# The last shared groups of a decoder layer: order of normalisation, loads by tile, and one weighted addition moved

### What is the reference?

```python
x = layernorm(x + dilated_attention(x))
x = layernorm(x + long_convolution(ctx, ctx, x, ssm_kernel, D))
# mixture of experts: 16 experts of width 256, top 2, and one shared expert of width 512
for e in range(N_EXPERTS):
    h = silu(flat @ Wu[e]) * (flat @ Wg[e])
    out = out + combine[:, e:e + 1] * (h @ Wd[e])
out = out + silu(flat @ Su[0]) * (flat @ Sg[0]) @ Sd[0]
x = layernorm(x + out)
```

### What does the change do?

In the last groups, a late tile is normalised in the down stage of its own group instead of in the up stage of the next group; on ScalarE these normalisations are put between the rounding steps (`tile_high`) of the next group's transposed tiles. Rows are loaded tile by tile (256 KB) as each tile's output has been stored, instead of a group at a time. In the stage of the sorted tiles, the eight base tiles and group 3's rows, which were all issued in one step, are issued one per step. On VectorE the first weighted addition of the late tile goes between the hidden product and the subtraction that follows ScalarE's rounding, the second behind it, and the early tile's two follow after that.

```diff
-    PER = -(-EARLY // (AFTER - 1))
+    PER = EARLY // 4
...
-        judged += [early_tile(k, j) for j in range(SC) if early_tile(k, j) is not None]
-        judged += [late_tile(k, j) for j in range(GT)]
-        for j in range(SC):
-            finished += [late_tile(k - 1, j)] if k > 1 else []
-            finished += [early_tile(k, j - 1)] if j and early_tile(k, j - 1) is not None else []
-        finished += [early_tile(k, SC - 1)] if early_tile(k, SC - 1) is not None else []
-    finished += [late_tile(AFTER, j) for j in range(GT)]
+        finished += early_tiles(k) + [late_tile(k, j) for j in range(GT)]
+    judged = finished
...
+            def load_tile(t):
+                g, j = t // GT, t % GT
+                sp.dma_start(m_x[:, g % 2, j], x2r[t * P:(t + 1) * P]).then_inc(m_xs[g % 2], 16)
+
             def load_group(g):
-                sp.dma_start(m_x[:, g % 2], group_rows(x2r, g)).then_inc(m_xs[g % 2], 16)
+                for j in range(GT):
+                    load_tile(g * GT + j)
...
-                    for i in range(OR):
-                        load_base(i)
-                    if BEFORE % 2:
-                        load_group(BEFORE)
-
-            pipelined(sp, NX, XR, [(load_sorted, 0), (store_sorted, 5), (load_bases, 6)])
+                if isinstance(t, int) and t < OR:
+                    load_base(t)
+                elif isinstance(t, int) and t < OR + GT:
+                    load_tile(BEFORE * GT + t - OR)
+
+            pipelined(sp, NX, XR, [(load_sorted, 0), (store_sorted, 5), (load_bases, 8)], unrolled=5)
...
-                if t >= EARLY and t % GT == GT - 1 and t // GT + 2 < GROUPS:
-                    load_group(t // GT + 2)
+                if t >= EARLY and t + 2 * GT < NT:
+                    load_tile(t + 2 * GT)
...
             for k in range(1, AFTER + 1):
+                g = BEFORE + k - 1
                 for j in range(SC):
-                    silu(BEFORE + k - 1, j)
-                    if k > 1:
-                        normalise_out(late_tile(k - 1, j))
+                    silu(g, j)
                     if j and early_tile(k, j - 1) is not None:
                         normalise_out(early_tile(k, j - 1))
                 if early_tile(k, SC - 1) is not None:
                     normalise_out(early_tile(k, SC - 1))
-                if k < AFTER:
-                    group_high(BEFORE + k)
-            for j in range(GT):
-                normalise_out(late_tile(AFTER, j))
+                for j in range(GT):
+                    if k < AFTER:
+                        if j == 0:
+                            tile_high(g + 1, 0)
+                            tile_high(g + 1, 1)
+                        if j < GT - 2:
+                            tile_high(g + 1, j + 2)
+                    normalise_out(late_tile(k, j))
...
                 for j in range(SC):
-                    hidden(g, j)
+                    hidden_product(g, j)
+                    add_expert(late_tile(k, j), 0)
+                    group_hidden_low(g, j)
+                    add_expert(late_tile(k, j), 1)
                     i = early_tile(k, j)
-                    combine([late_tile(k, j)] + ([i] if i is not None else []))
                     if i is not None:
+                        add_expert(i, 0)
+                        add_expert(i, 1)
                         statistics(i, o_b[:, i % OR], o_a2, gathered.index(i) + 1)
```

More of the change, by code:

```diff
@@ L29, in hold, with pipelined @@
     eng.sem_inc(passed, 1)
-def pipelined(eng, n, ring, steps):
+def pipelined(eng, n, ring, steps, unrolled=0):
     deepest = max(lag for _, lag in steps)
-    first = max(1, -(-deepest // ring))
+    first = max(1, -(-deepest // ring), unrolled)
     for k in range(first * ring):
@@ L98, in early_tile, with early_tiles @@
         i = (k - 1) * PER + j
-        return i if j < PER and k < AFTER and i < EARLY else None
+        return i if j < PER and i < EARLY else None
     def late_tile(k, j):
         return (BEFORE + k - 1) * GT + j
-    gathered, judged, finished = [], [], []
+    def early_tiles(k):
+        return [early_tile(k, j) for j in range(SC) if early_tile(k, j) is not None]
+    gathered, finished = [], []
     for k in range(1, AFTER + 1):
@@ L107, in decoder_layer @@
             gathered += [late_tile(k, j)] + ([early_tile(k, j)] if early_tile(k, j) is not None else [])
-        judged += [early_tile(k, j) for j in range(SC) if early_tile(k, j) is not None]
-        judged += [late_tile(k, j) for j in range(GT)]
-        for j in range(SC):
-            finished += [late_tile(k - 1, j)] if k > 1 else []
-            finished += [early_tile(k, j - 1)] if j and early_tile(k, j - 1) is not None else []
-        finished += [early_tile(k, SC - 1)] if early_tile(k, SC - 1) is not None else []
-    finished += [late_tile(AFTER, j) for j in range(GT)]
-    assert sorted(gathered) == sorted(judged) == sorted(finished) == list(range(NT))
+        finished += early_tiles(k) + [late_tile(k, j) for j in range(GT)]
+    judged = finished
+    assert sorted(gathered) == sorted(finished) == list(range(NT))
     x_rows = x.rearrange("b n d -> (b n) d")
@@ L258, in decoder_layer @@
         assert GT == XR
-        e_y = m_x[:, 0]
+        e_y = m_x[:, (BEFORE + 1) % 2]
         e_h = m_h[:, :, 0:F]
@@ L513, in load_bases @@
                         sp.wait_ge(m_sto[g % 2], (g // 2 + 1) * 16)
-                    for i in range(OR):
-                        load_base(i)
-                    if BEFORE % 2:
-                        load_group(BEFORE)
-            pipelined(sp, NX, XR, [(load_sorted, 0), (store_sorted, 5), (load_bases, 6)])
+                if isinstance(t, int) and t < OR:
[3 more added lines that the diff above has]
+            pipelined(sp, NX, XR, [(load_sorted, 0), (store_sorted, 5), (load_bases, 8)], unrolled=5)
             for u in range(XR):
                 sp.wait_ge(e_sto[u], 16 * len(range(u, NX, XR)))
-            for g in range(BEFORE + BEFORE % 2, BEFORE + 2):
-                load_group(g)
+            load_group(BEFORE + 1)
             for n, t in enumerate(finished):
@@ L671, in tile_T @@
                 if j == 0:
-                    pe.wait_ge(m_xs[g % 2], (g // 2 + 1) * 16)
+                    pe.wait_ge(m_xs[g % 2], (g // 2 + 1) * 16 * GT)
                     wait(pe, m_ug, g * SC)
@@ L888, in shared_high, with tile_high @@
                                          ).then_inc(m_wh, 1)
+            def tile_high(g, j):
+                act.wait_ge(m_xT, g * GT + (j + 1))
+                nc.scalar.activation(m_xTh[:, :, j * P:(j + 1) * P],
+                                     ps[:, j % 2, :].rearrange("p (c t) -> p c t", c=NC), ACT.Copy
+                                     ).then_inc(m_xThd, 1)
             def group_high(g):
                 for j in range(GT):
[L892 to L895, removed]
+                    tile_high(g, j)
             def silu(g, j):
@@ L948, in copy_result @@
                     for g in range(BEFORE - 2, BEFORE):
-                        if g % 2 == 0:
-                            act.wait_ge(m_sto[0], (g // 2 + 1) * 16)
+                        if g % 2 == (BEFORE + 1) % 2:
+                            act.wait_ge(m_sto[g % 2], (g // 2 + 1) * 16)
                 act.wait_ge(e_yp, t + 1)
@@ L1216, in tile_low, with hidden_product @@
                     m_xTh[:, :, cols]).then_inc(m_xTld, 1)
-            def hidden(g, j):
+            def hidden_product(g, j):
                 dve.wait_ge(m_sd, g * SC + (j + 1))
@@ L1221, in hidden, with group_hidden_low @@
                                         ).then_inc(m_hd, 1)
+            def group_hidden_low(g, j):
                 dve.wait_ge(m_hh, g * SC + (j + 1))
@@ L1224, in hidden @@
                                         ).then_inc(m_hl, 1)
+            def hidden(g, j):
+                hidden_product(g, j)
+                group_hidden_low(g, j)
             def add_shared(g, j):
@@ L1289, in _, with add_expert @@
             pipelined(dve, NX, XR, [(sorted_low, 0), (sorted_hidden, 1), (hidden_low, 2)])
[L1292 to L1296, removed]
+            def add_expert(t, k):
+                x, q = m_x[:, t // GT % 2, t % GT] if t >= EARLY else o_b[:, t % OR], gathered.index(t)
+                if k == 0:
                     if t < EARLY:
@@ L1299, in combine @@
                     dve.wait_ge(o_in[q % OR], (q // OR + 1) * 16 * TOPK)
[L1300 to L1303, removed]
+                else:
                     dve.wait_ge(o_a1, q + 1)
-                    nc.vector.scalar_tensor_tensor(x, o_g[:, q % OR, 1], r_w[:, 1, t:t + 1], x, ALU.mult, ALU.add
-                                                   ).then_inc(o_a2, 1)
+                nc.vector.scalar_tensor_tensor(x, o_g[:, q % OR, k], r_w[:, k, t:t + 1], x, ALU.mult, ALU.add
+                                               ).then_inc(o_a2 if k else o_a1, 1)
             def statistics(t, x, done, count):
```

### What did one profiled run look like?

The page is one execution under the profiler, slowest core; times in us unless marked ns, Lnnn a source line. Parts: engine busy times, 40 slices in busy tenths (PEclk is TensorE's granted clock), DMA queues, the critical chain, the costliest instruction groups (busy, mean ns, idle before and its releaser), DMA issues.

```text
span 1336.9 us, 26588 instructions
## 1 busy us (share of the span) xinstructions
PE 1165.6 (87%) x8496; PEld 1023.2 (77%) x8497; DVE 695.9 (52%) x2067; ACT 456.8 (34%) x774; POOL 789.5 (59%) x583
## 2 busy tenths in 40 slices
PE   6875899999998999799857999999999996684876
PEld 5664899999998998577645888888888874574665
DVE  5882777768777776664311332233333244544634
ACT  3884333433333342321112333333333322212312
POOL 6899888886887862027794645865653045514300
PEclk9996999999999999699978999999999997887988
DMA  8896465564655642629866455554543255515312
GB/s 288 272 294 178 95 196 161 149 201 136 164 162 172 160 134 102 240 94 336 317 233 254 153 170 187 204 198 163 195 166 110 95 183 164 163 58 180 87 54 57
DMA packets 100424, 231.35 MB, mean 173 GB/s; under 512 B 10896, under 2 KB 10896, under 8 KB 97792
## 3 DMA queue, kind: packets, MB, share of 16 engines
q1 hardware_dynamic: 87520, 168.60, 41.0%
q0 software_dynamic: 12832, 61.88, 13.5%
HBM read 143.50 MB, written 86.93 MB: 172 GB/s over the span
## 4 chain that ended last, share of the span: by engine, by line
PE 66%; POOL 13%; issue 7%; DMA 6%; DVE 5%; ACT 2%; SPq 1%; POOLq 0%; DVEq 0%; ACTq 0%
PE ps L755 24%; PE ps L627 19%; PE ps L641 5%; POOL sorted_rows L1443 5%; PE ps L705 4%; POOL o_g L1493 4%; PE ps L692 3%; PE ps L745 3%; DMA m_x<-x_rows 2%; PE ps L585 2%; PE ps L614 2%; POOL a_diag L1363 2%; POOL n_rstd L1374 1%; PE ps L737 1%; DMA e_x<-sorted_rows 1%
## 5 line engine op out<-in xcount | busy, mean ns | idle before, releaser
L627 PE MATMUL ps<-c_kvh,c_gh 128*128 128x256 f32 (+1 forms) x640 | 201.6, 315 | 9.6 <-DVE c_za L1067 9.5
L755 PE MATMUL ps<-e_ws,e_xTh 128*128 x632 | 206.2, 408 | 2.0 <-DVE e_xTl L1037 1.2
L1410 POOL TENSOR_TENSOR c_kvl<-c_kv,c_kvh 128x2304 fp32r<-128x2304 f32 x32 | 165.4, 5167 | 71.7 <-ACT c_kvh L833 69.9
L627 PE MATMUL ps<-c_kvh,c_gl 128*128 128x256 f32 (+1 forms) x640 | 190.8, 298 | 0.0
L627 PE MATMUL ps<-c_kvl,c_gh 128*128 128x256 f32 (+1 forms) x640 | 190.6, 298 | 0.0
L1456 POOL TENSOR_TENSOR e_ws<-e_w,one 128x3072 fp32r<-128x3072 f32 x17 | 90.1, 5302 | 126.8 <-PE ps L755 126.5
L692 PE MATMUL ps<-m_xTh,e_ws 128*128 128x512 f32 x512 | 161.1, 393 | 3.0 <-DVE m_xTl L1037 3.0
L755 PEld LDWEIGHTS ps<-e_ws,e_xTh 128*128 128x128 f32 x632 | 114.8, 192 | 23.7 <-issue 2.8
L627 PEld LDWEIGHTS ps<-c_kvh,c_gh 128*128 128x128 f32 x640 | 122.5, 191 | 12.2 <-DVE c_za L1067 6.5
L1037 DVE TENSOR_TENSOR e_xTl<-ps,e_xTh 128x512 fp32r<-128x512 f32 x79 | 54.7, 692 | 145.7 <-ACT e_xTh L929 145.5
L1048 DVE TENSOR_TENSOR c_zb<-ps,c_qT 128x160 f32<-128x160 f32 (+2 forms) x384 | 70.5, 239 | 113.3 <-PE ps L627 89.3
(11 more groups left out here) (169 smaller groups left out, 2444.5 us busy)
## 6 DMA issues: line engine op xcount, KB each, us to landing
e_w<-in_weights POOLq DMA_DIRECT2D x18, 1536.0 KB, 7.2
sorted_rows<-zeros SPq DMA_DIRECT2D x16, 1280.0 KB, 8.3
e_x<-sorted_rows SPq DMA_DIRECT2D x79, 256.0 KB, 2.7
sorted_results<-m_x SPq DMA_DIRECT2D x79, 256.0 KB, 2.0
c_kT<-in_ctx SPq DMA_DIRECT2D x32, 384.0 KB, 7.3
a_xT<-in_x_segments_columns SPq DMA_DIRECT2D x32, 256.0 KB, 4.3
a_x<-in_x_segments SPq DMA_DIRECT2D x32, 256.0 KB
x_reversed<-a_x SPq DMA_DIRECT2D x64, 128.0 KB, 3.5
```

What stands on the lines that cost most here:

```text
L627: last = nc.tensor.matmul(acc, a[:, u % 4, g], b[:, u % 2, m, lo:hi], start=(n == 0), stop=(n == 3 * (NC - c) - 1))
L755: last = nc.tensor.matmul(bank, a[:, c * P:(c + 1) * P], b, start=(n == 0), stop=(n == 3 * rows - 1))
L1410: nc.gpsimd.tensor_tensor(c_kvl[:, u % 2], c_kv[:, u % 2], c_kvh[:, u % 2].bitcast(F32), ALU.subtract).then_inc(c_kvld, 1)
```

### How long did it take before?

| | us |
|---|---|
| median of 3 runs | 1343.63 (1337.91 to 1346.91) |
| the profiled execution | 1338.52, span 1336.9 |
| TensorE busy in the span | 1165.6 (87%) |
| VectorE, ScalarE, GpSimd busy | 695.9, 456.8, 789.5 |
| mean granted TensorE clock | 0.941 |

### Faster or slower?

The kernel now needs 3.8% less time.

| | before | after |
|---|---|---|
| median, us | 1344.79 (4 runs, 1337.91 to 1346.91) | 1291.71 (4 runs, 1291.56 to 1294.94) |
| ratio | | 0.962, 95% interval 0.9581 to 0.9658 |
| the profiled execution's span, us | 1336.9 | 1289.8 |
| TensorE busy, us | 1165.6 | 1164.2 |
| mean granted TensorE clock | 0.941 | 0.956 |

The work is the same to about 1 us; what went is time in which TensorE stood. The first fence is the timeline of SyncE's queue and of TensorE's transposes in the stage of sorted tiles, after; it answers to the earlier trace rows.

A forecast was written before the change was run, and what follows sets the result against it. The prediction took TensorE to bound the kernel, idle for loads where the change acts. It summed 9 us (sorted stage) and 32 us (last groups) to 41 us, 1343.6 - 41 = 1302 us, range 1289 to 1318.

The forecast's parts named there:

- some 30 us ahead: Last groups, k = 2, 3 and 4: with normalisation in the down stage, rows lie ready some 30 us ahead, ending TensorE's wait.
- 9 us in the stage of sorted tiles: Sorted stage: one load per step should take away TensorE's 7.93 us stand and the slower matmuls afterwards, 9 us.
- It isn't all gained: GpSimd paces the early tiles: Last groups: GpSimd takes about 7 us per early tile; ScalarE rounds the next group's tiles only behind that.
- the earlier weighted addition frees the gather slot some 1.2 us sooner: Last groups: gathers can start some 1.2 us sooner; k = 2's third transpose comes at about 1167.5 instead of about 1180.
- from 49.9 to 37.5, near its 37.06 us of matmuls: Group k = 4, with fewer gathers: its period falls from 49.9 to 37.5 us, near its 37.06 us of matmuls.
- Some 2 us go back to a slower clock: Last groups: after the new, shorter wait of TensorE, some 2 us are lost again to a slower clock.
- The way to a slower kernel: ScalarE waits between roundings: 3.5 us on TensorE's path at each of 16 costs 56 us, about 1358; slower by over 1%: 0.01.

### Why was the prediction right, and where its sizes were off?

The kernel went from 1344.79 to 1291.71 us; 1302 was predicted, with a range of 1289 to 1318.

The five last groups are called k = 1 to 5 here.

**Main cause.** TensorE had stood 46.4 us, in three stands (k = 2, 3 and 4), for rows of the next group, whose load could be issued only once the late tiles of the group before were normalised, and ScalarE did that in the next group's up stage. With the normalisation in the group's own down stage these waits are gone. The periods of the three groups went from 54.2, 52.9 and 49.9 us to 42.1, 43.1 and 35.4, 36.4 us in all. With that order alone put back, the kernel took 1312.54 us, 30.4 us of waits for rows were back, and the three periods together were 19.7 us longer. The rest of the 36.4 was held by what else is new in these groups, the smaller loads and the order of the additions; no run puts the old order and the loads by group back together.

The prediction had the rows ready "some 30 us ahead". In k = 2 the last of them was asked for 17.4 us before TensorE began their transposes (1129.03 and 1146.40), which was enough.

**Loading tile by tile is a substitute, not a second gain.** With the rows asked for only after the fourth tile, the stretch from the first sorted tile to the end was 609.1 us against 608.9. With the old order of normalisation, the waits were 30.4 us and not 46.4; some 10 us of that difference are the smaller last load (6.27, 6.23 and 4.80 us from its issue to TensorE's start, against 9.89, 10.05 and 7.22 for a whole group), and 6 us are that it was issued earlier, most likely by the new order of the additions, which that run kept. The Trainium skill, "Perfetto Trace Analysis", section "DMA Optimizations", says that splitting a transfer may let some of it start sooner: the trace agrees where the load was on the path, by these 10 us. Off the path no run loads a group in one piece.

**"9 us in the stage of sorted tiles" was right.** Eight base loads and a group's rows issued in one step put a sorted tile's load behind them, and TensorE stood 7.93 us. With the burst put back alone, it stood 7.55 us again, and that stretch was 9.5 us longer.

**"It isn't all gained: GpSimd paces the early tiles" was right.** After the change the third transposes of k = 2 waited 4.23 us on a chain that leads to GpSimd's gathers and scales. Leaving out one of the two gathers of nine of the twelve early tiles (the rows of those tiles then come out wrong) took k = 2 and 3 to 37.5 us and the kernel to 1279.8.

**The first term mis-sized: "the earlier weighted addition frees the gather slot some 1.2 us sooner".** The start was right: in k = 2 the first gather came 3.65 us after the first Silu instead of 4.98. But the new order of additions also shortened GpSimd's pace, which the prediction kept at about 7 us a tile: the three early tiles took 20.0 us (1133.67 to 1153.69) instead of 20.9. So the third transposes (of the next group's third tile) came 25.7 us after the first Silu, where the forecast amounts to 26.8. With the additions alone put back, k = 2, 3 and 4 got 2.7, 1.5 and 3.5 us longer, and the kernel took 1300.26 us, 8.6 more than the changed one: TensorE stood 2 us longer in each of k = 2 and 3 for the last hidden rows and 0.5 us less at the third transposes, it stood 1.77 us in k = 4 for hidden rows it had not waited for, and the granted clock in these groups was 0.03 to 0.04 lower.

**The second term mis-sized: k = 4 "from 49.9 to 37.5, near its 37.06 us of matmuls".** That busy time was taken at a granted clock of 0.86. In the changed kernel the clock is 1.00 there, the matmuls take 34.92 us, and the period is 35.4.

**"Some 2 us go back to a slower clock" held only in part.** The down product after the third transposes took 3.81 us in k = 2, 4.86 in k = 3 and 2.77 in k = 4, where 2.77 is its length at full clock (2.4 GHz): 1.0, 2.1 and 0 us.

**The sum.** The last groups gave 36.4 us instead of 32, the sorted tiles and what stands between 10 instead of 9; the two profiled executions differ by 47.1 us, where 41 was predicted. The difference was 12.1, 9.8 and 14.5 us in k = 2, 3 and 4 where 10.6, 9.3 and 12.4 were forecast; every gain came out larger, so none of them hid a miss of another. 0.6 us of the 47.1 lie ahead of the sorted tiles. The medians differ by 53.1 us. The other 6 us were not forecast and stand in no trace: the one execution of before that was profiled (1338.52 us) was about 6 us below its kernel's median; the stages ahead of the sorted tiles end at times that vary by over 5 us between executions (first sorted transposes at 679.0 to 684.7 us in these kernels), and a single trace shows one draw of that. Later runs of the kernel before had medians of 1341.7 and 1338.28 us (seven runs each), so part of the 53.1 us is a high draw of before.

**The way to a slower kernel** (ScalarE waits for each late tile's scale between two roundings) didn't come: those waits are there, about 2 us each in the down stages, but in k = 2 and 3 the rounding behind them was released by TensorE's transposes, not by a normalisation, and k = 4 stands at 35.4 us with 34.92 us of matmuls in it.

### What carries over to other kernels?

Follow a wait for a load back to what allows the load to be issued: here a cheap ScalarE step that stood one stage too late in an in-order program cost three waits of 13 to 17 us, and once it was moved it no longer mattered whether the rows were asked for one tile at a time or all four at the end. Price such a move at the next thing that paces the stage, not at the whole wait; a stage with less of that work (here k = 4) shows where the floor is. When several parts are put back one by one, their losses (9.5, 9.5, 19.3 and 0.2 us here, 38.5 in all) need not add up to the whole (46.5), since some parts can stand in for each other.

### What did the runs show of the hardware?

GpSimd's scale of one tile (a 128x1 power) takes 0.55 us in most steps (median of the changed kernel) and up to 0.89 us when VectorE is in a weighted addition, which reads two tensors in SBUF. Timeline of the changed kernel, two such steps:

```profile
1138.75 1.53 DVE L1315 SCALAR_TENSOR_TENSOR o_b<-o_g,r_w,o_b 128x512 f32<-128x512 f32 x2
1139.02 0.89 POOL L1388 TENSOR_TENSOR n_rstd<-n_ve,n_power 128x1 f32<-128x1 f32 x1
...
1146.00 0.69 DVE L1321 BATCH_NORM_STATS2 n_st<-o_b 128x6 f32<-128x512 f32 x1
1146.02 0.58 POOL L1388 TENSOR_TENSOR n_rstd<-n_ve,n_power 128x1 f32<-128x1 f32 x1
```

Under the additions the scale took 0.89 us, beside statistics with one input 0.58. The Trainium skill, "SBUF — State Buffer", section "SBUF: two separate sides", says that a VectorE instruction with two SBUF inputs and a GpSimd instruction that reads SBUF share a port that one of them holds for a whole instruction; the trace agrees in direction (0.3 us longer), and no run here tells this cause from another. A gather took from 0.95 to 1.30 us of GpSimd's time in the same stretch, without so plain a pattern.

The granted clock fell after some stands of TensorE and not after others. In k = 2 and 3 of the changed kernel, with stands of 1.03 and 4.23 us shortly after each other, it was 0.92 over the period. It was 1.00 in the 37.5 us periods of the run with fewer gathers, with one stand of 2.49 us. Yet in the run with the additions put back, k = 4 had stands of only 1.77 and 0.57 us and a clock of 0.96. So the length of a stand alone does not tell what follows it, and no run here shows what does.
